# A decoder layer on eight cores: the first FFN units, the value splits and the weight pieces put in other places of the schedule

### What is the reference?

```python
x = _layernorm(x + self_attn(x))          # x (32, 56, 128); 16 heads of 8, 4 key groups, causal
x = _layernorm(x + cross_attn(x, ctx))    # ctx (32, 1500, 96); 8 heads of 64, softmax over 1500 keys
# FFN: softmax gate over 8 experts, the two best kept and renormalised, plus one shared expert
for e in range(8):
    y = y + w_per_expert[:, e:e+1] * ((silu(x @ w_gate[e]) * (x @ w_up[e])) @ w_down[e])
shared = (silu(x @ ws_gate) * (x @ ws_up)) @ ws_down
out = _layernorm(x + y + shared)
```

### Which lines change?

The change is to the schedule and to two waits of TensorE.

- Prologue: `v` of batch 0, `prod_vo`, `xq_lo` and `w` change places, `O` of pair 1 goes behind `mrow` of batch 0, and the fill matmuls ahead of batch 0 go from eight to three (the nine at the very start stay). In batch 0 the steps of pair 1's self-attention each come one step later, and the maxima per step follow `first_pace`.
- Values: the three splits of the next batch go from step 11 of the batch before and steps 1 and 5 of its own to steps 5, 7 and 9 of the batch before. The next load follows the third split.
- Weights: pieces 2 to 8 are split at other steps.
- End: `Y` of pair 0 comes one step earlier; in the FFN, gate and up of unit 3 and the transpose of unit 2 come ahead of the last part of `Y` of pair 1.
- Waits: `mrow` of batch 0 waits for one fewer bank to be freed.

```diff
--- before.py
+++ after.py
@@ -83,32 +83,34 @@
     add(("S1", 1, 0))
     groups("S4", 0, 0, 1, 2, 3)
     add(("prod_qk", 3), ("qk_out", 1), ("O", 0), ("ct", 0, 2), ("S1", 1, 1), ("S5", 0), ("S1", 1, 2), ("S6", 0),
-        ("stats1", 0), ("S1", 1, 3), ("prod_vo", 0), ("prod_vo", 1), ("vo_out", 0), ("x1", 0), ("S2", 1), ("S7", 0),
-        ("v", 0, 0), ("S8", 0, 0), ("S3", 1, 0), ("max", 0, 0), ("max", 0, 1), ("S8", 0, 1), ("w", 0))
-
-    between = {3: [("S3", 1, 1), ("xq_lo", 0, 0)], 4: [("v", 0, 1), ("S3", 1, 2)],
-               5: [("S3", 1, 3), ("xq_lo", 0, 1)], 6: [("v", 0, 2), ("prod_vo", 2)],
-               7: [("S4", 1, 0), ("S4", 1, 1), ("S4", 1, 2), ("S4", 1, 3)], 8: [("ct", 1, 0), ("prod_vo", 3), ("vo_out", 1)],
-               9: [("O", 1), ("w", 1)], 10: [("ct", 1, 1)], 11: [("max", 1, 0), ("max", 1, 1)]}
+        ("stats1", 0), ("S1", 1, 3), ("prod_vo", 0), ("x1", 0), ("S2", 1), ("fill", 1, 0), ("S7", 0), ("prod_vo", 1),
+        ("S8", 0, 0), ("vo_out", 0), ("S3", 1, 0), ("max", 0, 0), ("max", 0, 1), ("S8", 0, 1), ("w", 0))
+
+    between = {2: [("v", 0, 0)], 3: [("S3", 1, 1)], 4: [("S3", 1, 2), ("v", 0, 1)], 5: [("S3", 1, 3), ("xq_lo", 0, 0)],
+               6: [("prod_vo", 2), ("v", 0, 2)], 7: [("S4", 1, 0), ("S4", 1, 1), ("S4", 1, 2), ("S4", 1, 3)],
+               8: [("ct", 1, 0), ("prod_vo", 3), ("vo_out", 1)], 9: [("w", 1)], 10: [("ct", 1, 1)],
+               11: [("xq_lo", 0, 1), ("max", 1, 0), ("max", 1, 1)]}
     for k in range(2, MAXES):
         add(("max", 0, k), *between.get(k, ()))
-        if k in (2, 5, 6, 8, 9, 10):
+        if k == 9:
             add(("fill", 1, 1))
-    add(("mrow", 0), ("max", 1, 2), ("fill", 2, 2))
-
-
-
-
+    add(("mrow", 0), ("max", 1, 2), ("O", 1), ("fill", 1, 2))
+
+
+
+
+    first_pace = (0, 1, 1, 1, 2, 2, 1, 1, 0, 0, 1, 1)
     maxes = [(n, k) for n in range(1, B) for k in range(MAXES)][3:]
     lane = {(n, 10): [("mrow", n + 1)] for n in range(B - 1)}
-    lane |= {(0, 0): [("S5", 1)], (0, 2): [("S6", 1), ("stats1", 1)], (0, 5): [("S7", 1)],
-             (0, 7): [("S8", 1, 0)], (0, 8): [("xq_lo", 1, 0)],
+    lane |= {(0, 1): [("S5", 1)], (0, 3): [("S6", 1), ("stats1", 1)], (0, 6): [("S7", 1)],
+             (0, 8): [("S8", 1, 0)], (0, 9): [("xq_lo", 1, 0)],
              (0, 11): [("S8", 1, 1)], (1, 2): [("xq_lo", 1, 1)]}
 
-    after = {(0, 3): [("x1", 1)], (3, 0): [("Y", 0, 0)], (3, 1): [("Y", 0, 1)], (3, 2): [("Y", 0, 2), ("stats2", 0)], (3, 4): [("x2", 0)],
+    after = {(0, 4): [("x1", 1)], (2, 11): [("Y", 0, 0)], (3, 0): [("Y", 0, 1)], (3, 1): [("Y", 0, 2), ("stats2", 0)],
+             (3, 3): [("x2", 0)],
              (3, 5): [("X2T", 0)], (3, 7): [("logits", 0)], (3, 9): [("gate", 0, 0)], (3, 10): [("gate", 0, 1)],
              (3, 11): [("gate", 0, 2)]}
-    weights = {(0, 2): 2, (0, 5): 3, (0, 9): 4, (1, 4): 5, (1, 8): 6, (2, 4): 7, (2, 8): 8}
+    weights = {(0, 3): 2, (0, 10): 3, (1, 1): 4, (1, 10): 5, (2, 1): 6, (2, 6): 7, (2, 10): 8}
     for n in range(B):
         for t in range(STEPS):
             add(("scores", n, t))
@@ -124,9 +126,9 @@
             elif n and t == 1:
                 add(("lo", n - 1, USES - 1))
             add(*after.get((n, t), ()))
-            if t or n:
-                add(*(("max", *m) for m in maxes[:1]))
-                del maxes[:1]
+            count = first_pace[t] if n == 0 else 1
+            add(*(("max", *m) for m in maxes[:count]))
+            del maxes[:count]
 
             if t == 5:
                 add(("sums", n, 0))
@@ -138,10 +140,8 @@
                 add(("ct", 1, 2))
             if t in (6, 8) and n + 2 < B:
                 add(("ct", n + 2, (6, 8).index(t)))
-            if t == 11 and n + 1 < B:
-                add(("v", n + 1, 0))
-            if t in (1, 5) and n:
-                add(("v", n, 1 + t // 5))
+            if t in (5, 7, 9) and n + 1 < B:
+                add(("v", n + 1, (t - 5) // 2))
 
 
     def unit(m):
@@ -151,10 +151,11 @@
 
     add(("lo", B - 1, USES - 1), ("sums", B - 1, 8), ("sums", B - 1, 9), ("gu", 0), ("gu", 1), ("sums", B - 1, 10),
         ("sums", B - 1, 11), ("hid", 0), ("hid", 1), ("save", B - 1), ("turn", 0), ("split", 0), ("gu", 2), ("hid", 2),
-        ("Y", 1, 0), ("turn", 1), ("split", 1), ("Y", 1, 1), ("down", 0), ("Y", 1, 2), ("stats2", 1))
-    between = {3: [("x2", 1)], 4: [("X2T", 1)], 5: [("logits", 1)], 7: [("gate", 1, 0)], 8: [("gate", 1, 1)],
+        ("Y", 1, 0), ("turn", 1), ("split", 1), ("Y", 1, 1), ("down", 0), ("gu", 3), ("turn", 2), ("split", 2),
+        ("hid", 3), ("Y", 1, 2), ("down", 1), ("stats2", 1))
+    between = {4: [("x2", 1), ("X2T", 1)], 5: [("logits", 1)], 7: [("gate", 1, 0)], 8: [("gate", 1, 1)],
                9: [("gate", 1, 2)], 10: [("early", 0)], 11: [("out", 0)], 12: [("put", 0)], 18: [("early", 1)]}
-    for m in range(3, PAIRS * UNITS + 2):
+    for m in range(4, PAIRS * UNITS + 2):
         unit(m)
         add(*between.get(m, ()))
     add(("out", 1), ("put", 1))
@@ -454,8 +455,8 @@
 
 
                 lane, k = turn(item)
-                behind = item[0] == "Y" and item[2] or not data and SCHEDULE.index(item) < PROLOGUE
-                wait(pe, lane_free[lane], k - 1 if behind else k)
+                behind = item[2] if item[0] == "Y" else int(not data and SCHEDULE.index(item) < PROLOGUE)
+                wait(pe, lane_free[lane], k - behind)
                 return bank_of(item)
 
             def give(item, ins):
@@ -558,7 +559,7 @@
 
             def mrow(item, n):
 
-                bank = take(item)
+                bank = take(item, n > 0)
                 pe.wait_ge(masks_set, 4)
                 pe.wait_ge(negm_set, n + 1)
                 for r in range(ROWS):
```

### What does the profiler show before the change?

One profiled execution on the slowest core, in us unless ns is written; L12 is line 12 of the kernel. 1 busy time (PEld: TensorE's weight loads), 2 busy tenths in 40 slices (PEclk: granted clock), 3 DMA queues, 4 the chain that ended last, 5 costly groups with the idle time before them and its releaser, 6 DMA issues.

```text
span 152.4 us, 2216 instructions; the slowest of 8 cores (148.7 to 152.4 us)
## 1 busy us (share of the span) xinstructions
PE 137.0 (90%) x735; PEld 104.7 (69%) x735; DVE 104.8 (69%) x222; ACT 90.9 (60%) x164; POOL 69.7 (46%) x74
## 2 busy tenths in 40 slices
PE   6998987997969989999996999998999979999960
PEld 2865455554848868888784687896887858768850
DVE  0277373969588978988773856497467696798552
ACT  3555624953695778799628948758569423443420
POOL 8916253569099974669705645144530001301001
PEclk9999999999999999999999689999999999999996
DMA  6799941045705423104440002100000000000000
GB/s 133 162 228 153 205 148 73 0 114 129 191 31 149 126 87 103 50 0 110 85 159 7 0 4 108 44 0 0 0 0 0 4 0 2 2 0 8 12 0 15
DMA packets 4675, 10.07 MB, mean 66 GB/s; under 512 B 660, under 2 KB 2884, under 8 KB 4664
## 3 DMA queue, kind: packets, MB, share of 16 engines
q1 hardware_dynamic: 4520, 9.78, 26.1%
q10 hardware_dynamic: 144, 0.15, 0.4%
HBM read 9.81 MB, written 0.11 MB: 65 GB/s over the span
## 4 chain that ended last, share of the span: by engine, by line
PE 54%; DVE 21%; POOL 8%; DMA 7%; issue 4%; ACT 4%; POOLq 0%; DVEq 0%
DMA v_raw<-in_ctx_n 7%; PE ps_a L621 5%; PE ps_u L657 4%; PE ps_u L659 4%; PE ps_u L658 4%; DVE mx L945 4%; PE ps_b L642 4%; DVE r_ln L970 3%; PE ps_b L643 3%; PE ps_b L644 3%; DVE p_lo L953 3%; PE ps_a L717 3%; PE ps_a L675 2%; PE ps_b L707 2%; PE ps_a L677 2%
## 5 line engine op out<-in xcount | busy, mean ns | idle before, releaser
L945 DVE TENSOR_REDUCE mx<-ps_a 112x1 f32<-112x500 f32 x48 | 31.6, 671 | 13.3 <-PE ps_a L621 12.9
L953 DVE TENSOR_TENSOR p_lo<-p_whole,p_hi 125x896 fp32r<-125x896 f32 x24 | 30.1, 1253 | 4.9 <-ACT p_whole L832 4.9
L830 ACT ACTIVATE p_hi<-ps_b 125x896 fp32r<-125x896 f32 x24 | 22.1, 919 | 15.9 <-PE ps_b L644 15.9
L1116 POOL TENSOR_TENSOR v_lo<-v_raw,v_hi 125x384 fp32r<-125x384 f32 x12 | 14.7, 1226 | 17.5 <-ACT v_hi L733 17.5
L832 ACT ACTIVATE p_whole<-ps_b 125x896 f32<-125x896 f32 x24 | 22.0, 915 | 0.0
L621 PE MATMUL ps_a<-ct_hi,xq_hi 96*112 96x500 f32 x48 | 20.6, 432 | 1.5 <-DVE mx L945 0.9
L1110 POOL TENSOR_TENSOR ct_lo<-ct_raw,ct_hi 96x500 fp32r<-96x500 f32 x12 | 18.1, 1517 | 4.4 <-ACT ct_hi L733 4.4
L1090 POOL TENSOR_TENSOR rstd<-mv,eps 112x1 f32<-112x1 f32 x6 | 3.2, 538 | 36.8 <-DVE mv L921 36.8
L642 PE MATMUL ps_b<-xq_hi,ct_hi 97*125 97x448 f32 x48 | 18.2, 379 | 1.4 <-POOL ct_lo L1110 1.4
L657 PE MATMUL ps_u<-p_hi,v_hi 125*97 125x448 f32 x48 | 18.6, 387 | 0.1
L659 PE MATMUL ps_u<-p_hi,v_lo 125*96 125x448 f32 x48 | 18.0, 375 | 0.0
(11 more groups left out here) (224 smaller groups left out, 287.2 us busy)
## 6 DMA issues: line engine op xcount, KB each, us to landing
w_raw<-in_w_all SPq DMA_DIRECT2D x9, 384.0 KB, 5.2
ct_raw<-in_ctx_t SPq DMA_DIRECT2D x12, 187.5 KB, 7.1
v_raw<-in_ctx_n SPq DMA_DIRECT2D x4, 562.5 KB
p_whole<-in_x_wqk SPq DMA_DIRECT2D x1, 448.0 KB, 7.8
p_whole<-in_x_wvo SPq DMA_DIRECT2D x1, 448.0 KB, 11.3
cst<-in_consts SPq DMA_DIRECT2D x1, 180.0 KB, 3.4
sw<-in_s_w ACTq DMA_DIRECT2D x1, 145.5 KB, 3.2
xt<-in_x_t SPq DMA_DIRECT2D x1, 112.0 KB, 3.4
```

Source lines behind the costliest of these rows:

```text
L830: act_f(p_hi[use % 3][0:KT, :, :], src, ACT.Exp, scale=X_SCALE)
L945: reduce(mx[:, r, chunk:chunk + 1], ps_a[k % 2][0:PT, 0:CHUNK], AX.X, ALU.max).then_inc(a_max, 1)
L953: tt(p_lo[use % 3][0:KT, :, :], p_raw[use % 2][0:KT, :, :], bits(p_hi[use % 3][0:KT, :, :]), ALU.subtract).then_inc(plo_set, 1)
```

### How fast was the old version?

| what | value |
|---|---|
| median of 3 runs | 153.66 us (153.42 to 153.95) |
| the profiled execution's own time | 154.17 us |
| its span, slowest core (core 5) | 152.4 us |
| spans of cores 0 to 7 | 149.7, 151.5, 148.9, 148.8, 149.2, 152.4, 150.1, 148.7 us |
| mean granted clock of cores 0 to 7 | 0.982, 0.986, 0.989, 0.991, 0.989, 0.981, 0.979, 0.989 |
| busy on core 5: TensorE, VectorE, ScalarE, GpSimd | 137.0, 104.8, 90.9, 69.7 us |
| chain that ended last on core 5 | PE 54%, DVE 21%, POOL 8%, DMA 7%, issue 4%, ACT 4% |

### What did the forecast say?

The prediction took TensorE, busy 137.0 of 152.4 us, to bound the kernel. From 153.66 us it took 0.7 (value stall), 0.8 (two waits) and 0.2 (warming matmuls): 151.96, say 152.0 us, range 150.2 to 154.0 us.

### Faster or slower?

The edit cost 2.2% of the run time.

The changed kernel takes 156.72 us (median of 4 runs, 155.79 to 157.21) against 153.54 us before (4 runs, 153.06 to 153.95): a ratio of 1.0224, with a 95% interval of 1.0175 to 1.0274, so it is slower, by 3.2 us between the medians; whether by more than 2% the interval leaves open. Ratios and their intervals go by executions in the same state of the chip, while the medians given here take in all of them, so a ratio need not be the quotient of two medians. The profiled execution took 155.79 us; its slowest core, core 3, spans 154.0 us, the eight cores 151.0, 150.7, 153.6, 154.0, 152.4, 152.0, 152.3 and 151.4 us. The mean granted clock is 0.946 to 0.979, where it was 0.979 to 0.991.

The account below looks back on a forecast made before the run.

Parts of the forecast that it names:

- Unit 3's gate and up put ahead "should fill the 0.71 us wait": FFN opening: fills TensorE's wait at 125.71 us; 0.8 us gained together with the shorter wait at 44.30 us.
- the old value stall: Third batch's values, core 5: ScalarE stood 3.51 us, TensorE 1.41 us; the next 15 us at clock 0.89 cost 1.65 us.
- The value splits: Third batch's values: new split places remove the load stall and give core 5 back about 3 us.
- eight steps in place of six, at 1.46 us each: Between value load and first split: the longer room was to exceed the 10.4 us the load took.
- The worth of it: Value stall's 3 us count only about 0.7 us, since the slowest core would then be one like core 1.
- The first query transpose and the paced maxima: At 44.30 us: later transpose of pair 1 and thinned maxima shorten the wait; 0.8 us together with the FFN wait.
- The five warming matmuls: Prologue: dropping five of eight gains 0.2 us, as VectorE's maxima pace that stretch.
- The way in which the prediction saw itself losing: Prologue: fewer warming matmuls cost every core 1.65 us of clock, giving about 154.6 us; chance of slower 0.18.

### Why was the prediction wrong?

The prediction was 152.0 us and faster; the measured time is 156.72 us and slower, by 2.2% (1.0175 to 1.0274). The main cause is the FFN opening: the new order of the first FFN units and of the output projection of pair 1. It leaves TensorE one wait of 1.96 us, and on some cores the clock falls to half behind it. With it alone changed, the kernel before becomes slower by 1.6% (0.7 to 2.5%), 155.89 us. With it alone put back, the changed kernel is at 1.0053 (1.0020 to 1.0085) of the kernel before, 153.76 us. The rest of the change costs that half per cent, about 0.8 us. The two add up to the whole, about 2.1 of 2.2%.

**Unit 3's gate and up put ahead "should fill the 0.71 us wait". This step failed.** It did fill it, and a wait of 1.96 us came in its place, on every core of the four kernels profiled with the new opening. Two things make it, both read from the timelines; no run took them apart:

1. The wait ahead of the transpose of pair 1's normalised rows is the end of a chain on VectorE: eight scaled sums, statistics, the normalisation. The change puts unit 3's activation and unit 2's split into the middle of that chain. VectorE's timeline before, core 5, where the last two heads follow the three before them at once:

```profile
122.65 1.12 DVE L970 SCALAR_TENSOR_TENSOR r_ln<-ps_u,ry,r_ln 112x128 f32<-112x128 f32 x3
123.69 0.16 DVE L961 RECIPROCAL ry<-ps_b 112x2 f32<-112x2 f32 x1
...
126.11 0.41 DVE L925 TENSOR_SCALAR x_ln<-ps_b,mv,rstd 112x128 f32<-112x128 f32 x1 [0.25 <-POOL rstd L1092]
```

and after, core 3, with the split and the activation between them:

```profile
122.04 1.12 DVE L971 SCALAR_TENSOR_TENSOR r_ln<-ps_u,ry,r_ln 112x128 f32<-112x128 f32 x3
123.08 0.38 DVE L1042 TENSOR_TENSOR v_lo<-ps_b,v_hi 128x224 fp32r<-128x224 f32 x1
123.38 0.47 DVE L1037 SCALAR_TENSOR_TENSOR ct_raw<-ps_a,wt,p_s 112x256 f32<-112x256 f32 x1
123.77 0.16 DVE L962 RECIPROCAL ry<-ps_b 112x2 f32<-112x2 f32 x1
...
126.19 0.41 DVE L926 TENSOR_SCALAR x_ln<-ps_b,mv,rstd 112x128 f32<-112x128 f32 x1 [0.22 <-POOL rstd L1093]
```

   Counted from the first heads' sum of three, the reciprocal comes 1.73 us later instead of 1.04 us. That 0.69 us is what the stretch from the first gate-and-up matmul to the transpose gained, 10.97 against 10.29 us, on every core.

2. Gate and up of unit 3 had been the work that TensorE did while this chain ran. Done earlier, it no longer covers the chain. TensorE ran dry once for 1.96 us, where it had stood 0.27 and 0.71 us with work between. An idle time of 1.08 us from 117 to 128 us became 2.05 us.

**The price of a longer wait is not the wait alone.** The prediction reckoned a clock loss for the old value stall and for the warming matmuls, but none for the place where the change joined two waits. Behind the 1.96 us, seven cores of eight fell to half clock with the FFN opening alone changed, two of eight in the profiled execution of the whole change, three and two in the other two kernels with the new opening. No core fell there in the five kernels with the old opening, the kernel before among them. A core that fell took 27.2 to 27.3 us from the transpose to the end in place of 25.7, so about 1.5 us more (two cores took 28.7 and 28.8 us). Since the slowest of eight cores is the time, it is enough that one core falls: 0.68 and 1.5 us make 2.2 us of the slowest core, near the 2.5 us (1.6%) that the opening alone cost.

**The value splits: the stall went, but not by the reckoning given.** The prediction said that eight steps in place of six, at 1.46 us each, would cover a load of 10.4 us and give core 5 about 3 us back. From 66 to 99 us TensorE is now busy without a gap at full clock on all cores. But the eight steps, 11.7 us, count from the third split, and the load is issued 2.8 us behind it. From issue to first split there was room for 6.8 us and is room for 9.2 us, less than the 10.4 us that the load of core 5 had taken. Yet ScalarE waited for it on none of the 24 cores profiled with a room of 9.2 us (three kernels), whereas on 8 of the 32 cores profiled with the old places (four kernels) ScalarE came to that split only 9.4 to 11.0 us after the issue, having waited. So the loads came sooner in the new places, which the prediction did not count on and no run explains.

The worth of it was put at only 0.7 us, since core 1 was said to owe its length mostly to the clock in the prologue. That was half of it: before, core 1 began its scores 1.4 us later than core 7, and its stretch from there to the first gate and up was 1.4 us longer, with ScalarE standing 2.54 us for the same load. In the event the time got little of the 3 us for another reason: the earlier part lost on every core. From the first scores to the first gate and up the slowest core went from 78.55 us only to 77.78 us, and the five cores that had been short, 75.0 to 75.4 us, went up to 76.4 to 77.8 us. The value splits were never changed alone.

**The first query transpose and the paced maxima "should shorten the 1.05 us wait": this failed too.** The wait became 1.85 us, for a maximum. All cores of the changed kernel fell to half clock at least once between 34 and 52 us; before, one of eight did, and two more between 24 and 28 us. With the maxima paced evenly (and the FFN opening put back) the three cores that fell after 42 us no longer did, and although the waits grew (one of 1.45 us now for a subtraction on VectorE that takes 3.12 us beside GpSimd's splits, 1.07 us by itself), 153.76 us became 153.23 us, 1.0019 (0.9987 to 1.0050) of the kernel before. So of the 0.8 us that everything outside the FFN opening loses, the gain at the value splits among it, about 0.5 us goes with the uneven pace. Which items of the early order make the wait that is left is open.

**The five warming matmuls: a gain of 0.2 us was forecast, and no run shows one.** Without six of the eight the kernel before was slower by 0.8% (0.3 to 1.4%); five alone were not tried. In the changed kernel, nine in place of three brought full clock from 34 to 42 us on seven cores instead of two, and yet 156.43 us, not told apart from 156.72 us, since the later falls and the FFN opening stayed. The way in which the prediction saw itself losing, 154.6 us with every core losing clock in the prologue for want of warming matmuls, happened in part: on six of eight cores a fall began between 34.9 and 37.3 us. It was not the main cause.

**The pieces were priced one by one, and they do not add up.** The kernel with the prologue and batch 0 alone changed took 159.44 us, 1.0386 (1.0279 to 1.0493) of the kernel before and more than the whole change: the reciprocal root that pair 1's normalisation needs stood on GpSimd behind a weight split and a key split (1.83 and 2.09 us), 2.96 us after its input was ready. In the full change, where that weight piece is split one step later, it was 0.32 us; that this piece makes the difference is not shown by a run. With the prologue and batch 0 alone put back, values and weights stood in the new places beside the old prologue, and VectorE's subtraction took 3.73 us beside GpSimd's work, where the longest before was 2.69 us; TensorE then waited 1.63 us for it on six cores of eight.

### What carries over to other kernels?

Before work of the bottleneck engine is pulled ahead, ask which chain on another engine it had been covering, and write down the longest single wait that will be left, not only the sum of waits: here two short ones with work between cost no clock, and one of 1.96 us did. It is no full account: in the early part core 3 fell at 34.9 us without a wait over 0.55 us since 20 us. Where the slowest of eight cores counts, a fall that takes a core only now and then is paid nearly in full. An in-order engine's short item in a latency chain belongs ahead of its long splits, and such moves have to be read together.

### What did the runs show of the hardware?

- Cores that run the same program with the same waits do not all lose the clock behind a wait, and nothing read here tells which will: after 1.96 us of waiting, cores of one execution divide into those that fall and those that do not (2 of 8 in the changed kernel, 7 of 8 with the FFN opening alone changed). Windows wholly within a fall read 0.50, those outside 1.00, which are 1.2 and 2.4 GHz; no other level was granted on any core of the nine profiled kernels. The Trainium skill, page "TensorE: Matmul & The Clock Gate", Part 1 on the clock gate, says that "the default state is throttled, and activity releases the throttle", and its table gives 1.2 GHz for the idle state and 2.4 GHz for the busy one. The two levels in the windows here agree with it.
- A fall need not wait for a full stop. Between 34 and 42 us in the changed kernel core 3 fell within a window of 2 us in which TensorE was still busy for 1.58 us (34 to 36 us, mean clock 0.73); its waits in the 2 us before the fall were 0.40 and 0.13 us.
- VectorE's subtraction of two SBUF tiles of 125x896 took 1.07 to 1.10 us by itself and up to 3.75 us while GpSimd ran its splits. Beside one split alone it mostly stayed at 1.08 us; it took over 3 us only where four items of GpSimd followed each other beside it. Reading a maximum from PSUM took 0.64 to 0.68 us, with GpSimd busy or idle. So the place of GpSimd splits can set the length of work on VectorE too.
